# Order of the first loads, fewer warm-up matmuls, weights split one by one, and reciprocals issued by ScalarE in a two-layer transformer kernel

## Chip, cores and metric

The kernel runs as one program on the 8 cores of one Trainium2 chip. No core sends anything to another: each reads its own layout of the inputs and writes the 256 tokens that it owns. Time is device time of one execution in microseconds (us), that of the slowest core.

## What is computed

Two transformer layers on x of 2 x 1024 tokens and 256 features. Each has an attention part and an expert part, and each part is fed by a layer norm that is scaled and shifted by a modulation vector made from c:

```python
mod = (silu(c) @ wmod).reshape(2, 6, 1, 256)      # sa, ca, ga, sb, cb, gb
h = layernorm(x) * (1 + ca) + sa
x = x + ga * attention(h)                          # ga, gb kept at least 0.25 in size
h = layernorm(x) * (1 + cb) + sb
x = x + gb * experts(h)
```

The attention of the first layer goes through latents of 64 values, c_q and c_kv, from which the heads are made:

```python
c_kv, c_q = x @ W_DKV + b_DKV, x @ W_DQ + b_DQ
k_c, v_c, q_c = c_kv @ W_UK + b_UK, c_kv @ W_UV + b_UV, c_q @ W_UQ + b_UQ
k_r, q_r = (x @ W_KR + b_KR) * pe, (x @ W_QR + b_QR) * pe      # shared by the 16 heads
scores = einsum("bhsd,bhtd->bhst", cat(q_c, q_r), cat(k_c, k_r)) / sqrt(16)
ctx = einsum("bhst,bhtd->bhsd", softmax(scores), v_c);  out = ctx @ W_O + b_O
```

Its expert part has 32 experts of 96 hidden values, of which the 8 with the largest softmax weight count per token, normalised to sum 1. The second layer has linear attention with elu + 1 features and 8 experts, 2 per token, beside a shared one.

## The kernel before

Every core computes the first layer for all 1024 tokens of its batch entry and the second for its own 256. Tokens lie in eight tiles of 128, x[:, 0:8, :], and in two chunks of 512. All engines run instruction streams written out by hand, joined by semaphores; an engine that waits holds everything behind it in its own stream.

**The head.** SyncE issues the loads in one row (lines 354 to 367): first half of x, cT, the first third of the first layer's modulation weights, second half of x, the latent weights wd, b81 and the rotary table pe81, the three up weights wuq, wuk and wuv with one semaphore ld_up, the other modulation weights, bd and bd8. TensorE starts with 26 matmuls on zeros (keep_clock, line 906, called in line 909), which write a bank that nobody reads, and then makes the modulation columns (line 816) from the load ld_mod[0]. VectorE takes the statistics of the first half of x (line 1326), normalises it (line 1353), copies the modulation columns, and does the same with the second half. TensorE transposes each half (line 825), and ScalarE writes it scaled and shifted as hT (line 573). From hT TensorE makes the latents of queries and of keys for both chunks (line 831), four in all; VectorE adds bias and table (line 1365), ScalarE casts to float16 (line 598), and VectorE makes the low half of each (line 1370), counted in lat_lo.

GpSimd fills the tile vals, waits for the second half of x, issues three small loads (gw0, gw1, bq, line 461), waits for all three up weights (ld_up), and splits each into a high and a low float16 part (lines 465 and 467, up_split counts six). Then come small constants. TensorE waits for up_split 6 and lat_lo, and projects the first group of heads for both chunks (line 839); with that begins the row of maxima.

**The maxima and the attention.** A maximum (line 885) is a pair of matmuls whose result VectorE reduces (line 1391); it gives the largest score of each row, which is taken off before the exponential. The first 16 stand in a row, with projections and values (lines 851, 857) between them; the values, from m == 2 on, are the first to read the third up weight wuv, and the other modulation weights are first read at m == 9. The remaining maxima are spread over 64 steps of scores (line 958), exponentials (ScalarE, line 705) and values (line 972). The row sums of the softmax come out of the value matmul.

**The first layer's experts.** They run in 2 x 24 rounds tau: 24 tiles of 128 hidden values for either chunk. A round is gate and up (line 1158, twelve matmuls of 512 columns), SiLU by ScalarE (line 751), two products by VectorE (lines 1660, 1681), a cast to float16 by ScalarE (line 744), a low half by VectorE (line 1551), and two rounds later the down projection (line 1231). Beside the rounds of the first chunk the attention of the second chunk is finished, by a calendar of rounds (RECIP1 = 1, SPREAD1 = 5, OUT1 = 9, ...): VectorE inverts the row sums and cuts them into three bfloat16 parts, six steps at two per round in rounds 1 to 3 (reciprocal_part, lines 1405 to 1411), the last of which raises rsum_ready; load_reciprocals of SyncE (line 385) brings the parts to the tile rT by three DMAs; and in round 5 TensorE waits for them (ld_rT[1]) and spreads them over the head columns (line 978). SyncE's stream in this stretch loads the routing weights wbc of each round from round 4 on (line 448); the reciprocals stand in it ahead of round 7. GpSimd at the same time loads the expert weights in pairs of tiles, 768 KB each (line 518), and splits them (lines 528, 532).

## Time and profile before

| | us |
|---|---|
| median of 3 runs (lowest, highest) | 523.16 (521.9, 524.58) |
| profiled execution, device time | 522.71 |
| its span on the slowest core, core 1 | 520.8 |
| its spans on all cores | 516.7 to 520.8 |
| TensorE busy with matmuls on core 1 | 499.2 (96%) |
| VectorE, ScalarE, GpSimd busy | 365.0, 269.5, 178.3 |

A span runs from a core's first to its last instruction; the device time is longer by what lies around it. Times in the rows below are microseconds from the start of the core's span. In a timeline, a row is a group of like instructions in a run: start, length, engine, line, operation, destination and sources with their shapes, count, and in brackets the idle time of the engine just before, with what ended it. Matmul ends are modelled, so the lengths of neighbouring rows can overlap. A trailing q, as in SPq, marks the engine's DMA-issuing stream. PEclk is the granted clock of TensorE, 1.00 being 2.4 GHz and 0.50 being 1.2 GHz.

### The profile page before, as it was taken

The page shows a single profiled execution, that of the slowest core. Times are in us where ns is not written, and L with a number is a line of the kernel's source. Part 1 is how long each engine was busy: PE and PEld are TensorE (multiplying, and loading weights), DVE is VectorE, ACT ScalarE, POOL GpSimd, SP SyncE. Part 2 cuts the span into 40 slices and gives each one's busy share as a digit, 9 for nine tenths or more (in the row PEclk, how much of TensorE's full clock was granted, in tenths as well). Part 3 has the DMA queues.
Part 4 walks back from the last instruction along what each step waited for, and adds up shares of the span by engine and source line. Part 5 has one row for each costly group of instructions (what it writes and reads, how often), then busy time and mean ns, then how long its engine had stood idle before and what let it go on. Part 6 is the DMA issues. An engine that isn't in the chain of part 4 may idle for free.

```text
span 520.8 us, 7926 instructions; the slowest of 8 cores (516.7 to 520.8 us)
## 1 busy us (share of the span) xinstructions
PE 499.2 (96%) x2938; PEld 234.7 (45%) x2938; DVE 365.0 (70%) x595; ACT 269.5 (52%) x493; POOL 178.3 (34%) x297
## 2 busy tenths in 40 slices
PE   8899999999999999999979999999999999998896
PEld 4333222222222222532535666656665565655574
DVE  4697988989999997355746459986758356475644
ACT  3664677878787777488312234443343244234431
POOL 2614930000000547769992019999103000000000
PEclk9999999999999999999989999999999999999999
DMA  7651828200000031213554113634222112100000
GB/s 188 219 127 32 195 83 194 50 0 2 1 3 1 5 123 46 97 42 121 159 165 134 42 60 102 187 116 148 96 66 91 62 42 63 39 1 0 2 1 20
DMA packets 19447, 40.71 MB, mean 78 GB/s; under 512 B 4906, under 2 KB 6875, under 8 KB 19278
## 3 DMA queue, kind: packets, MB, share of 16 engines
q1 hardware_dynamic: 16082, 24.26, 17.0%
q0 software_dynamic: 3168, 15.89, 9.4%
q8 instruction: 23, 0.38, 0.3%
q14 instruction: 14, 0.11, 0.1%
q10 hardware_dynamic: 160, 0.07, 0.1%
HBM read 33.37 MB, written 0.39 MB: 65 GB/s over the span
## 4 chain that ended last, share of the span: by engine, by line
PE 76%; DVE 11%; ACT 4%; DMA 3%; issue 3%; SPq 1%; POOL 1%; DVEq 0%
PE psum L1158 24%; PE psum L1231 11%; PE psum L958 11%; PE psum L972 10%; PE psum L885 7%; DVE mpart L1391 3%; PE psum L982 3%; ACT shared L705 2%; DMA stage<-in_wuv 2%; PE psum L1111 2%; PE psum L839 2%; PE psum L906 1%; DVE arena L1681 1%; DMA wt_place<-sparts 1%; DVE shared L1660 1%
## 5 line engine op out<-in xcount | busy, mean ns | idle before, releaser
L1391 DVE TENSOR_REDUCE mpart<-psum 128x2 f16<-128x1024 f32 x128 | 150.7, 1220 | 14.7 <-PE psum L885 13.3
L705 ACT ACTIVATE shared<-psum 128x512 f32<-128x512 f32 x256 | 137.2, 601 | 40.4 <-PE psum L958 39.6
L1158 PE MATMUL psum<-arena 128*128 128x512 f16 (+1 forms) x720 | 153.9, 360 | 0.9 <-DVE arena L1662 0.9
L751 ACT ACTIVATE shared<-psum 128x512 f32<-128x512 f32 (+1 forms) x60 | 33.1, 554 | 139.4 <-PE psum L1158 139.4
L1158 PEld LDWEIGHTS psum<-arena 128*128 128x128 f16 x720 | 70.1, 98 | 60.9 <-issue 2.8
L1660 DVE TENSOR_TENSOR shared<-psum,shared 128x512 f32<-128x512 f32 (+1 forms) x56 | 36.5, 652 | 86.2 <-PE psum L1158 82.5
L528 POOL CAST arena<-stage 128x256 f16<-128x256 f32 x114 | 44.7, 437 | 144.4 <-PE psum L972 111.9
L958 PE MATMUL psum<-arena 97*128 97x512 f16 x256 | 82.0, 386 | 1.7 <-ACT shared L705 1.3
L532 POOL TENSOR_TENSOR arena<-stage,arena 128x256 f16<-128x256 f32 x114 | 82.4, 752 | 1.6
L1231 PE MATMUL psum<-arena,shared 128*128 128x256 f16 x648 | 81.1, 274 | 1.1 <-DVE shared L1551 0.9
L1231 PEld LDWEIGHTS psum<-arena,shared 128*128 128x128 f16 x648 | 62.6, 98 | 20.6 <-DVE shared L1551 2.1
L972 PE MATMUL psum<-shared,arena 128*32 128x512 f32 x512 | 68.2, 605 | 0.9 <-ACT shared L705 0.7
L958 PEld LDWEIGHTS psum<-arena 97*128 97x128 f16 x256 | 20.6, 97 | 77.6 <-ACT shared L705 57.4
L885 PE MATMUL psum<-arena 32*128 32x512 f16 x256 | 49.2, 384 | 1.5 <-DVE mpart L1391 1.4
L1551 DVE TENSOR_TENSOR shared<-arena,shared 128x512 f16<-128x512 f32 (+1 forms) x60 | 43.7, 728 | 2.0 <-ACT shared L744 1.9
L744 ACT ACTIVATE shared<-arena 128x512 f16<-128x512 f32 (+1 forms) x60 | 34.8, 580 | 7.8 <-DVE arena L1681 7.4
L1681 DVE TENSOR_TENSOR arena<-wbc,shared 128x512 f32<-128x512 f32 x44 | 37.3, 848 | 0.0
L885 PEld LDWEIGHTS psum<-arena 32*128 32x128 f16 x256 | 11.9, 90 | 44.9 <-DVE mpart L1391 22.2
L906 PE MATMUL psum<-arena 128*128 128x512 f16 (+1 forms) x74 | 20.2, 414 | 1.4 <-DVE arena L1320 1.4
L972 PEld LDWEIGHTS psum<-shared,arena 128*32 128x32 f32 x512 | 10.1, 108 | 17.9 <-ACT shared L705 14.2
L982 PE MATMUL psum<-wsel,arena 128*128 128x256 f32 x64 | 15.3, 382 | 0.7 <-DVE arena L1441 0.6
L518 POOL DMA_DIRECT2D stage<-in_w_moe x19 | 10.8, 570 | 9.4 <-POOL arena L532 5.0
(178 smaller groups left out, 370.3 us busy)
## 6 DMA issues: line engine op xcount, KB each, us to landing
stage<-in_w_moe POOLq DMA_DIRECT2D x19, 768.0 KB, 5.4
arena<-arena SPq DMA_DIRECT2D x48, 128.0 KB, 2.9
wbc<-routing_d SPq DMA_DIRECT2D x29, 192.0 KB, 2.8
wbc<-routing_d SPq DMA_DIRECT2D x30, 128.0 KB, 2.9
wbc<-routing_d SPq DMA_DIRECT2D x29, 64.0 KB, 2.6
arena<-in_wmod SPq DMA_DIRECT2D x1, 1536.0 KB, 14.8
x<-in_x SPq DMA_DIRECT2D x2, 512.0 KB, 7.0
arena<-in_wmod SPq DMA_DIRECT2D x1, 1024.0 KB, 11.8
```

Of the source, the lines that this page charges most:

```text
L528: ins = v.tensor_copy(w_h[:, k, o], src[:, k, o])
L532: ins = v.tensor_tensor(w_l[:, k, o], src[:, k, o], w_h[:, k, o], ALU.subtract)
L705: nc.scalar.activation(probs[:, r % 2, i, :], bank[slot_bank(score_slot(h, r, i))], ACT.Exp, scale=DH ** -0.5).then_inc(exp_done, 1)
L885: ins = mm(ps[:, o * CH:(o + 1) * CH], srcq[rows, g, 0, q * CH + t * P:q * CH + (t + 1) * P], srck[rows, g, 0, kh * CH:(kh + 1) * CH], sta ...
L958: mm(bank[slot_bank(slot)], kst[0:97, g, i, r * P:(r + 1) * P], qst[0:97, g, i, q * CH:(q + 1) * CH], start=True, stop=True).then_inc(s_re ...
L972: ins = mm(bank[3][32 * i:32 * i + 32, :], vals[:, r, c:c + 32], probs[:, r % 2, i, :], start=(r == 0), stop=(r == NT - 1))
L1158: ins = mm(bank[b][:, 0:w], W[:, j, wh, o:o + P], h[:, k, cols], start=(n == 0), stop=(n == len(terms) - 1))
L1231: ins = mm(bank[t // 2][:, (t % 2) * D:(t % 2 + 1) * D], act_h[:, tau % 4, t * P:(t + 1) * P], W[:, jw, wh, 2 * D:3 * D], start=(j == 0 an ...
L1391: v.tensor_reduce(mpart[:, h % 2, kh, t * HG + 2 * j:t * HG + 2 * j + 2], ps.rearrange("p (o s) -> p o s", o=2), AX.X, ALU.max).then_inc(m ...
L1551: v.tensor_tensor(alo[:, tau % 4, 0:w], wgu[:, tau % 2, 0:w], ahi[:, tau % 4, 0:w], ALU.subtract).then_inc(s["a_ready"], 1)
L1660: v.tensor_tensor(gu[:, e, 0:w], bank[4][:, 0:w], sil[:, e, 0:w], ALU.mult).then_inc(s["u_read"], 1)
L1681: v.tensor_tensor(wgu[:, e, 0:w], weight, gu[:, e, 0:w], ALU.mult).then_inc(s["wgu_done"], 1)
```

## The change

SyncE waits for the first half of x before it issues the second half, and with it every load behind. The three up weights get a semaphore each; GpSimd splits each as soon as it has landed, and TensorE waits for four split steps ahead of the projections and for all six ahead of the first values. The head has 21 fillers instead of 26. In the experts VectorE does three reciprocal steps a round, in rounds 1 and 2; and for the second chunk ScalarE, in its round 3, waits for the parts and issues the three DMAs, instead of SyncE. For the first chunk SyncE still does.

```diff
@@ SyncE, loads
             sp.dma_start(wmod[:, 0, :, 0:2 * D], a["wmod0"][:, :, 0:2 * D]).then_inc(ld_mod[0], 16)
+            sp.wait_ge(ld_x[0], 16)
             sp.dma_start(x[:, CT:NT, :], a["x"][CH:S, :].rearrange("(n p) d -> p n d", p=P)).then_inc(ld_x[1], 16)
...
-            for dst, src in ((up32[0], a["wuq"]), (up32[1], a["wuk"]), (up32[2], a["wuv"])):
-                sp.dma_start(dst, src).then_inc(ld_up, 16)
+            for k, w in enumerate(("wuq", "wuk", "wuv")):
+                sp.dma_start(up32[k], a[w]).then_inc(ld_up[k], 16)
@@ SyncE, load_reciprocals
-            def load_reciprocals(c):
-                sp.wait_ge(rsum_ready, c + 1)
+            def load_reciprocals():
+                sp.wait_ge(rsum_ready, 1)
                 for k in range(3):
-                    sp.dma_start(rT[k * H:(k + 1) * H, c, :], sparts[:, c, k, :]).then_inc(ld_rT[c], 16)
+                    sp.dma_start(rT[k * H:(k + 1) * H, 0, :], sparts[:, 0, k, :]).then_inc(ld_rT[0], 16)
...
-                if tau == BY_TABLE + AHEAD:
-                    load_reciprocals(1)
@@ GpSimd
-            pool.wait_ge(ld_up, 3 * 16)
             for k in range(3):
+                pool.wait_ge(ld_up[k], 16)
                 v.tensor_copy(up16[k][:, 0, :], up32[k]).then_inc(up_split, 1)
@@ ScalarE, first layer's experts
+                        if tau == RECIP1 + 2:
+                            act.wait_ge(rsum_ready, 2)
+                            for k in range(3):
+                                act.dma_start(rT[k * H:(k + 1) * H, 1, :],
+                                              sparts[:, 1, k, :]).then_inc(ld_rT[1], 16)
@@ TensorE
-            keep_clock(hhi[:, 0, :], 7, 26)
+            keep_clock(hhi[:, 0, :], 7, 21)
...
-            pe.wait_ge(up_split, 6)
+            pe.wait_ge(up_split, 4)
...
                 if m == 2:
                     pe.wait_ge(lo_done, 2)
+                    pe.wait_ge(up_split, 6)
                     project_values(SIDE_A, 0, (0, 1))
@@ VectorE, second_chunk
-                    if RECIP1 <= tau < RECIP1 + 3:
-                        for o in range(2):
-                            reciprocal_part(1, 2 * (tau - RECIP1) + o)
+                    if RECIP1 <= tau < RECIP1 + 2:
+                        for o in range(3):
+                            reciprocal_part(1, 3 * (tau - RECIP1) + o)
```

## Rows read from the trace of the kernel before

**Rows 1.** Cores: span and mean granted TensorE clock of each core.

```profile
core 0: 516.7 us, clock 1.000
core 1: 520.8 us, clock 0.997
```

**Rows 2.** Core 1, chain that ended last, 0 to 60: start, length, what.

```profile
2.50 0.58 SPq L358
...
7.69 10.04 DMA stage<-in_wuv
```

**Rows 3.** Core 1, timeline of TensorE in the head.

```profile
11.90 1.46 PE L906 MATMUL psum<-arena 128*128 128x512 f16 x6
...
15.61 1.09 PE L825 MATMUL psum<-ident,arena 128*128 128x128 f32 x8 [0.37 <-DVE arena L1353]
...
22.90 0.82 PE L839 MATMUL psum<-arena 81*128 81x512 f16 x3 [0.97 <-POOL stage L467]
...
25.59 0.39 PE L885 MATMUL psum<-arena 32*128 32x512 f16 x4
```

**Rows 4.** Core 2, timeline of TensorE in the head.

```profile
9.16 1.84 PE L816 MATMUL psum<-sc,arena 128*128 128x1 f32 x16
...
16.07 5.62 PE L831 MATMUL psum<-arena,stage 128*81 128x512 f32 x12
...
24.67 0.40 PE L885 MATMUL psum<-arena 32*128 32x512 f16 x4
```

**Rows 5.** Core 6, timeline of TensorE in the head.

```profile
26.39 0.39 PE L885 MATMUL psum<-arena 32*128 32x512 f16 x4
```

**Rows 6.** Core 1, timeline of TensorE in the first expert rounds.

```profile
247.21 0.39 PE L1049 MATMUL psum<-idb,prob 128*96 128x128 bf16 x4
...
268.18 0.39 PE L978 MATMUL psum<-wt_place,arena 48*128 48x512 bf16 x1 [3.26 <-DMA wt_place<-sparts]
268.50 2.70 PE L1158 MATMUL psum<-arena 128*128 128x512 f16 x6
```

**Rows 7.** Core 6, timeline of TensorE in the first expert rounds.

```profile
248.23 0.39 PE L1049 MATMUL psum<-idb,prob 128*96 128x128 bf16 x4
```

**Rows 8.** Core 1, windows: busy per engine, PEclk, DMA share, GB/s at the end.

```profile
262.00:264.00 2.00, 2.00 (x17) 1.50 (x16) 1.58 (x2) 0.17 (x1) 2.00 (x6) 1.00 0.32 57
...
268.00:270.00 2.00, 1.82 (x5) 0.66 (x6) 0.00 (x0) 0.00 (x0) 1.70 (x5) 0.65 0.04 13
```

**Rows 9.** Core 0, timeline of TensorE in the first expert rounds.

```profile
265.75 0.39 PE L978 MATMUL psum<-wt_place,arena 48*128 48x512 bf16 x1 [1.79 <-DMA wt_place<-sparts]
```

**Rows 10.** Core 1, timeline of VectorE in the first expert rounds.

```profile
257.05 0.56 DVE L1407 TENSOR_TENSOR sums<-sums,sparts 128x64 f32<-128x64 f32 x1
...
260.49 0.71 DVE L1407 TENSOR_TENSOR sums<-sums,sparts 128x64 f32<-128x64 f32 x1
261.24 0.20 DVE L1411 CAST sparts<-sums 128x64 bf16<-128x64 f32 x1
```

**Rows 11.** Core 1, timeline of SyncE's issues in the first expert rounds.

```profile
261.46 1.91 SPq L385 DMA_DIRECT2D wt_place<-sparts  x3
```

**Rows 12.** Core 1, timeline of ScalarE in the first expert rounds.

```profile
261.06 0.60 ACT L751 ACTIVATE shared<-psum 128x512 f32<-128x512 f32 x1 [3.00 <-PE psum L1158]
```

**Rows 13.** Core 1, instructions of line 385, then landings of line 518.

```profile
L385 SPq DMA_DIRECT2D wt_place<-sparts x6: 584/602/632, 171.4 to 262.8; - x6
...
DMA to landing us min/median/max: 1.8/3.4/5.4
...
DMA to landing us min/median/max: 4.6/5.4/12.4
```

**Rows 14.** Core 1, timeline of GpSimd in the head.

```profile
21.70 0.39 POOL L465 CAST stage<-stage 81x256 f16<-81x256 f32 x1
```

**Rows 15.** Core 1, timeline of VectorE in the head.

```profile
5.49 1.41 DVE L1326 BATCH_NORM_STATS2 st<-x 128x6 f32<-128x256 f32 x4 [4.09 <-DMA x<-in_x]
...
11.78 1.41 DVE L1326 BATCH_NORM_STATS2 st<-x 128x6 f32<-128x256 f32 x4 [0.23 <-DMA x<-in_x]
```

**Rows 16.** Core 3, timeline of TensorE in the head.

```profile
16.82 5.39 PE L831 MATMUL psum<-arena,stage 128*81 128x512 f32 x12
```

More of the change, by code:

```diff
@@ L226, in build @@
         ld_c, ld_ident, ld_const, ld_gw = sem("ld_c"), sem("ld_ident"), sem("ld_const"), sem("ld_gw")
-        ld_wd, ld_pe, ld_up = sem("ld_wd"), sem("ld_pe"), sem("ld_up")
+        ld_wd, ld_pe, ld_up = sem("ld_wd"), sem("ld_pe"), [sem(f"ld_up{k}") for k in range(3)]
         ld_minus = [sem(f"ld_minus{k}") for k in range(2)]
@@ L415, in _ @@
             load_max_row(5)
-            load_reciprocals(0)
+            load_reciprocals()
             for h in range(6, HALVES):
```

## The prediction

> **What bounds the kernel now.** I read the cores first, since the time is that of the slowest one [rows 1]: core 1 ends at 520.8 us with a mean granted clock of 0.997, core 0 at 516.7 us with 1.000. So 4.1 us separate two cores that run the same program. The profiled execution took 522.71 us, 1.91 us more than its longest span, and the median of the three runs is 523.16 us, 0.45 us above it. The chain that ended last is TensorE work nearly throughout; what matters is where it leaves TensorE. It does so twice beside the lines that this change touches.
>
> The first place is the head. The chain runs through SyncE's row of load issues and waits 10.04 us for the last up weight (wuv), so until 17.73 [rows 2]; GpSimd then splits all three weights, and TensorE, idle for 0.97 us, starts the first projection at 22.90 and the first maximum (line 885) at 25.59 [rows 3]. That moment I call H; it is 26.39 on core 6 and 24.67 on core 2, the core that did not wait for GpSimd there [rows 4, 5]. H is carried to the end one for one: the first router transpose (line 1049) comes 221.62 us after H on core 1 (25.59 to 247.21) and 221.84 us after it on core 6 (26.39 to 248.23) [rows 3, 5 to 7].
>
> The second place is the sixth expert round of the first layer. TensorE stands for 3.26 us until 268.18, for the reciprocals rT of the second chunk [rows 6]. And it costs more than itself: in 268 to 270 the granted clock averages 0.65, between its two levels of 2.4 and 1.2 GHz, and six matmuls of 512 columns, which take 1.46 us elsewhere, take 2.70 us [rows 3, 6, 8]. Core 0 waits 1.79 us at the same place [rows 9]. From the start of that matmul to the end of the span core 0 needs 516.7 - 265.75 = 250.95 us, core 1 520.8 - 268.18 = 252.62 us: the lower clock after the wait is worth 1.67 us.
>
> So with neither wait nor clock loss a core's span is H + 221.62 + (268.18 - 247.21 - 3.26 = 17.71) + 250.95 = **H + 490.28 us**. With the H of core 1 and its two losses this gives 520.8 again.
>
> **Part 1, the reciprocals.** Before, the six VectorE steps sit two to a round and the last ends at 261.44; SyncE issues the three DMAs in 1.91 us from 261.46 [rows 10, 11]. Now three steps sit in a round. The third step, 0.56 us, goes to the round before and pushes the next one by that much; the second round starts its three at about 257.6, and they cost 0.2 to 0.71 us each, 0.6 to 2.1 us together [rows 10]; with 1.5 us the parts are ready at 259.1 rather than 261.4. VectorE's own later work is pushed by about 0.8 us in that round; SiLU of the next round, for which it waits, runs at 261.06 anyway [rows 12], so this is hidden.
>
> ScalarE waits for the parts and issues the three DMAs itself. No row shows three such issues on ScalarE; by SyncE's, 1.91 us, they end at 261.0. Behind them in its queue stands the SiLU of 261.06: cost 0 to 0.2 us, and I take 0; if the parts came a microsecond later, that would fall on the SiLU and then on TensorE in part. The last DMA is issued at about 260.4, against 262.8. For its landing the rows give 1.8 to 5.4 us [rows 13]. The long ones began as the next expert weight load started to move: in 262 to 264 the DMA engines are busy only 0.32 of the time, and the landings came after [rows 8]. Issued 2.4 us earlier, the three DMAs meet that gap, so I take the short end with a little of the old load's tail: 262.5 to 263.5. TensorE wants them at 268.18 - 3.26 = 264.92. The wait goes whole, 3.26 us, and with it the 1.67 us of clock; next late would be nothing that these rows show. SyncE loses the three issues; the routing loads behind them move up, and no row shows TensorE waiting for those. **Worth 4.9 us on core 1, 1.8 us on core 0.**
>
> The Trainium skill (DMA: Bandwidth & Descriptors, Issuing engines are not separate DMA queues) holds that DMAs of all issuing engines run on the same 16 DMA engines and interleave, and another queue saves issue time only. By that rule ScalarE's queue brings nothing by itself. It is the second rival below; the sum above rests on when the engines are idle, not on whose queue it is.
>
> **Part 2, the up weights one by one.** GpSimd waits for all three until 17.73 and begins the third weight at 21.70, so two weights take it 4.0 us, 2.0 each [rows 2, 14]; TensorE wanted the projection 0.97 us before 22.90. With a semaphore for each weight the first two are split as they land, and TensorE waits for four counts instead of six; even if the second weight landed only at 17.7, it would be split at 19.7, with TensorE in the latents until 22.90 - 0.97 = 21.93 [rows 3]. The third is wanted two maxima after H. So the split leaves the path. Next late are the latents: behind the last one follow a sum, a cast and a low half before the fourth projection half can start. Core 2 shows this case already: its last latent ends at 16.07 + 5.62 = 21.69 and its H is 24.67, so 2.98 us later. Core 1 then has H = 24.91, and core 3, whose last latent ends latest (16.82 + 5.39 = 22.21), 25.19 [rows 16].
>
> **Part 3, x and the fillers.** On core 1 the second half of x is issued at 2.50 and wakes VectorE at 11.78 [rows 2, 15]; 3.83 us later TensorE transposes (15.61), and the latents end 6.32 us after that (21.93) [rows 3]. Now SyncE waits for the first half, and behind that wait stand x's second half and every later load. The first half has landed at about 5.4, as it wakes VectorE at 5.49 [rows 15], 4.7 us after its issue at the start; the later loads are then issued about 3 us later than before. GpSimd's gate loads stand behind x's second half too, ahead of its splits, and take it less than 2 us; the modulation loads at the end of the row are read only after the ninth maximum. The unknown is the landing. At best the second half takes what the first took alone, 4.7 us, and lands at 10.2, 1.5 us earlier, because wd, the up weights and wmod no longer move beside it; at worst, short of a rival, the DMA engines never run dry and it lands as before, at 11.7. I take 10.9, near the middle. The modulation weights' first part lands earlier for the same reason, and the five fillers fewer give 5 x 1.46/6 = 1.2 us [rows 3]: on core 2 TensorE is free for the modulation at 8.0 instead of 9.16 [rows 4]. From the modulation the latents end 21.69 - 9.16 = 12.5 us later on that core, whose second half of x did not hold it up, so at 20.5, or after x at 10.9 + 0.1 + 10.15 = 21.15; the later counts. Worth 0.8 us on core 1, 0 to 1.3 in bounds. The price of fewer fillers, if the load is late, is idle time of up to 1 us ahead of the modulation, shorter than any idleness after which these rows show a lower clock. On core 3 the same 0.7 us gives **H = 25.19 - 0.7 = 24.5**, my value for the slowest core, with 23.7 to 25.4 as bounds.
>
> **The sum.** 490.28 + 24.5 = 514.8 us of span, 516.7 us with the 1.91 us around it, against 522.71. The median shown is 0.45 us higher; part of its scatter is the wait that goes, so I add 0.3: **517.0 us**.
>
> **The rivals.** *First, x gains nothing.* If the engines work the queue in order, the second half never held up what was ahead of it, and delaying it brings nothing; then only the split counts, H = 25.2 and the time is 490.3 + 25.2 + 1.9 + 0.3 = 517.7. The Trainium skill (same page, Queues, rings and completion order) says that on each DMA engine descriptors are consumed in ring order, which is this rival. For it speaks that x's second half lands after the modulation weights; against it that 9.2 us is long for 512 KB where the first 512 KB took 4.7. Chance 0.22.
>
> *Second, rT is still late.* If the three DMAs again need 5.4 us, the last lands at 260.4 + 5.4 = 265.8, TensorE waits 0.9 us, too short for the clock by core 0's row: 517.9. Chance 0.15. This is also what the skill's rule on issuing engines gives.
>
> *Third, loads take as long from their issue as before.* x then lands at 5.5 + 9.2 = 14.7, the latents end at 24.9, H is 27.9, and the time is 490.3 + 27.9 + 1.9 + 0.3 = 520.4, the gain of the reciprocals less the loss of the head. Against it: the queue ahead of x is by then nearly empty. Chance 0.08.
>
> *Fourth, slower than before.* The expert weight loads show landings of up to 12.4 us [rows 13]. If rT on ScalarE's queue stood behind such a load in each DMA engine and took as long, it would land at 272.8, TensorE would wait 7.9 us and lose the 1.67 us of clock, and the time would be 526.6. It decides from a landing of about 8.9 us on, where the wait has eaten both gains; the longest of the six seen is 5.4. Chance 0.03.
>
> **How the numbers follow.** The forecast has 0.50, the rivals 0.22, 0.15, 0.08 and 0.03, and 0.02 is for what I don't see. A measurement of this kernel can tell about 0.5% from no change, so 520.5 is the bound of faster. Forecast and the first two rivals lie between 490.3 + 23.7 + 1.9 = 515.9 and 490.3 + 25.4 + 0.9 + 1.9 + 0.45 = 519.0 (both rivals at once). The three runs scatter by 1.3 us to either side of their median; half of that, 0.65 us, goes on both ends: 515.2 to 519.6. The third rival lies on the bound and is split over faster and same. Faster 0.93, same 0.04, slower 0.03.
>
> **What would show it.** No wait of line 978 for sparts, and a granted clock of 1.00 on every core in 260 to 275: part 1 right. Line 839 starting on the heels of line 831 with no idle time from GpSimd, and H 2.98 us after the last latent: part 2. The second statistics at 10.5 to 11.3 on all cores: part 3; at 11.8, the first rival; at 14 and later, the third. Spans that equal H + 490.3 on all cores would show the sum. It would be wrong if ScalarE's SiLU after the issues started well past 261 less the head's gain, if TensorE's clock fell in the head, or if something in the 221.6 us after H were no longer carried by H.

## Result: a third of the forecast gain

The changed kernel takes 521.99 us, the median of 20 runs, against 523.76 us for the kernel before on the same chip. The ratio is 0.9958 with a 95% interval of 0.9942 to 0.9975. The forecast was 517.0 us (515.2 to 519.6), so the time lies above the range, and the gain of 0.4% is inside the 0.5% that I had set as the edge of "same". Executions in which the cores of one die show a lower clock and a longer span than the others (2 of the 20, 3 of the 20 before) are left out of the ratios and of the core spans below. The profiled execution took 521.66 us, with these spans, by core:

```profile
core 0: 516.8 us, clock 0.999
core 1: 519.8 us, clock 0.992
...
core 7: 517.9 us, clock 0.995
```

The forecast wanted 514.8 us of the slowest; no core of the eight is below 515.9. Five moments of each core's timeline split its span: H (first maximum, now line 889), the first router transpose (now line 1054), the first spread (now line 982) without its wait, that wait, and the end. Means over the eight cores of the two profiled executions, worked out from those timelines:

| part | before | after |
|---|---|---|
| start to H | 25.28 | 25.37 |
| H to router transpose | 221.68 | 222.07 |
| router transpose to spread, less the wait | 17.71 | 17.97 |
| the wait for rT | 2.23 | 1.10 |
| spread to end | 252.05 | 250.95 |
| span | 518.95 | 517.46 |

So the wait halved, the clock loss behind it is gone (five cores had it before), nothing else got shorter, and the stretch ahead of the spread grew by 0.26 us. The timeline of TensorE on core 0 in the expert rounds, after (columns as in [rows 6]):

```profile
247.34 0.39 PE L1054 MATMUL psum<-idb,prob 128*96 128x128 bf16 x4
...
255.57 2.86 PE L1163 MATMUL psum<-arena 128*128 128x512 f16 x12
...
265.93 0.39 PE L982 MATMUL psum<-wt_place,arena 48*128 48x512 bf16 x1 [0.63 <-DMA wt_place<-sparts]
266.24 1.47 PE L1163 MATMUL psum<-arena 128*128 128x512 f16 x6
```

This answers to [rows 6, 9]: the wait was 1.79 us here and is 0.63; on core 2 it is 1.98, the longest of the eight. The six matmuls behind it take 1.47 us, the full-clock value. Why the wait stayed is in two other streams of the same core. First VectorE, which answers to [rows 10]:

```profile
254.36 1.81 DVE L1412 TENSOR_TENSOR sums<-sums,sparts 128x64 f32<-128x64 f32 x1
...
258.26 0.69 DVE L1414 CAST sparts<-sums 128x64 bf16<-128x64 f32 x1
258.98 0.62 DVE L1412 TENSOR_TENSOR sums<-sums,sparts 128x64 f32<-128x64 f32 x1
259.64 0.56 DVE L1416 CAST sparts<-sums 128x64 bf16<-128x64 f32 x1
```

and GpSimd, whose line 517 is the weight load that was line 518:

```profile
254.34 2.11 POOL L527 CAST arena<-stage 128x256 f16<-128x256 f32 x6
256.52 4.26 POOL L531 TENSOR_TENSOR arena<-stage,arena 128x256 f16<-128x256 f32 x6
261.07 0.57 POOL L517 DMA_DIRECT2D stage<-in_w_moe  x1 [0.30 <-POOL arena L531]
```

The third step takes 1.81 us, not 0.56, beside GpSimd's casts. The parts are ready at 260.2, 12.9 us after the router transpose, where the forecast had 259.1 on core 1's clock, 11.9 after it. ScalarE issues from 260.23 (these rows answer to [rows 11, 12]):

```profile
260.23 2.00 ACTq L761 DMA_DIRECT2D wt_place<-sparts  x3
262.33 0.60 ACT L750 ACTIVATE shared<-psum 128x512 f32<-128x512 f32 x1 [3.33 <-DVE arena L1686]
```

and of the three transfers the view of line 761 says, first on core 0, then on core 2:

```profile
L761 ACTq DMA_DIRECT2D wt_place<-sparts x3: 615/621/700, 260.2 to 261.6; - x3
...
DMA to landing us min/median/max: 1.9/4.3/4.6
...
DMA to landing us min/median/max: 3.2/5.0/5.6
```

On core 0 the first transfer lands in 1.9 us, the others in 4.3 and more. GpSimd's weight load of 768 KB goes out at 261.07; the second transfer was issued 0.1 us ahead of it, the third 0.5 us behind it.

In the head the second half of x is issued at 6.34 on core 1 and wakes VectorE at 12.31, later than before ([rows 15]: 11.78). VectorE of core 1, then TensorE of core 7:

```profile
12.31 1.40 DVE L1331 BATCH_NORM_STATS2 st<-x 128x6 f32<-128x256 f32 x4 [1.68 <-DMA x<-in_x]
```

```profile
6.80 0.81 PE L910 MATMUL psum<-arena 128*128 128x512 f16 x3
9.07 1.92 PE L820 MATMUL psum<-sc,arena 128*128 128x1 f32 x16 [1.46 <-DMA arena<-in_wmod]
10.85 1.58 PE L829 MATMUL psum<-ident,arena 128*128 128x128 f32 x8
12.22 2.67 PE L910 MATMUL psum<-arena 128*128 128x512 f16 x6
...
26.17 0.39 PE L889 MATMUL psum<-arena 32*128 32x512 f16 x4
```

On core 7 TensorE runs out of fillers, stands for 1.46 us, and then six filler matmuls take 2.67 us where [rows 3] has 1.46. Its mean granted clock in 9 to 20 us is 0.84; that of core 7 before was 1.00. Core 1, the slowest, lost its time elsewhere, in the attention. TensorE and then the windows (columns as in [rows 8]):

```profile
77.24 0.39 PE L962 MATMUL psum<-arena 97*128 97x512 f16 x1 [0.72 <-ACT shared L704]
...
77.92 1.94 PE L976 MATMUL psum<-shared,arena 128*32 128x512 f32 x8
```

```profile
76.00:78.00 2.00, 1.28 (x9) 0.29 (x13) 1.80 (x2) 1.41 (x3) 0.16 (x1) 0.94 0.01 2
78.00:80.00 2.00, 2.00 (x9) 0.23 (x9) 1.22 (x1) 0.65 (x2) 0.99 (x2) 0.50 0.52 106
```

The clock falls to its lower level right behind a short wait for ScalarE. Core 1 needs 224.67 us from H to the router transpose, 3.0 more than core 0's 221.66.

### The profile page after: what moved, and what is told of

Read it like the earlier page. It is cut to its first block, busy times and chain, and to the rows that moved or that the text cites. A ratio compares the mean times of both kernels' runs of the same rounds, so it can differ in the third digit from the quotient of the medians.

```text
span 519.8 us, 7917 instructions; the slowest of 8 cores (515.9 to 519.8 us)
## 1 busy us (share of the span) xinstructions
PE 500.2 (96%) x2933; PEld 233.8 (45%) x2933; DVE 366.0 (70%) x595; ACT 269.3 (52%) x493; POOL 178.7 (34%) x297
## 4 chain that ended last, share of the span: by engine, by line
PE 77%; DVE 12%; ACT 4%; DMA 3%; issue 3%; ACTq 0%; DVEq 0%
PE psum L1163 24%; PE psum L1236 11%; PE psum L962 11%; PE psum L976 10%; PE psum L889 7%; DVE mpart L1396 3%; PE psum L986 3%; ACT shared L704 2%; DMA x<-in_x 2%; PE psum L1116 2%; PE psum L843 1%; PE psum L910 1%; PE psum L835 1%; DVE arena L1686 1%; DVE arena L1358 1%
## 5 line engine op out<-in xcount | busy, mean ns | idle before, releaser
L1163 PE MATMUL psum<-arena 128*128 128x512 f16 (+1 forms) x720 | 152.7, 358 | 0.9 <-DVE arena L1667 0.9
L976 PE MATMUL psum<-shared,arena 128*32 128x512 f32 x512 | 69.9, 619 | 0.9 <-ACT shared L704 0.7
L1556 DVE TENSOR_TENSOR shared<-arena,shared 128x512 f16<-128x512 f32 (+1 forms) x60 | 41.9, 699 | 2.0 <-ACT shared L743 1.9
L889 PEld LDWEIGHTS psum<-arena 32*128 32x128 f16 x256 | 11.9, 91 | 45.7 <-DVE mpart L1396 23.1
L910 PE MATMUL psum<-arena 128*128 128x512 f16 (+1 forms) x69 | 19.3, 419 | 1.4 <-DVE arena L1325 1.4
L976 PEld LDWEIGHTS psum<-shared,arena 128*32 128x32 f32 x512 | 10.1, 109 | 18.1 <-ACT shared L704 14.5
L585 ACT ACTIVATE arena<-psum,mod 128x512 f16<-128x512 f32 (+1 forms) x12 | 8.1, 672 | 11.5 <-DVE arena L1462 7.5
```

Of the source, the lines that this page charges most:

```text
L889: ins = mm(ps[:, o * CH:(o + 1) * CH], srcq[rows, g, 0, q * CH + t * P:q * CH + (t + 1) * P], srck[rows, g, 0, kh * CH:(kh + 1) * CH], sta ...
L976: ins = mm(bank[3][32 * i:32 * i + 32, :], vals[:, r, c:c + 32], probs[:, r % 2, i, :], start=(r == 0), stop=(r == NT - 1))
L1163: ins = mm(bank[b][:, 0:w], W[:, j, wh, o:o + P], h[:, k, cols], start=(n == 0), stop=(n == len(terms) - 1))
L1556: v.tensor_tensor(alo[:, tau % 4, 0:w], wgu[:, tau % 2, 0:w], ahi[:, tau % 4, 0:w], ALU.subtract).then_inc(s["a_ready"], 1)
```

## Experiments

All times are in us. "Core span" is the mean over the eight cores and all executions that the comparison uses, with the value of the kernel before in the same comparison in brackets; the wait at the spread and H are from the one profiled execution of each kernel.

| kernel | ratio (95% interval) | core span | wait, mean | H, mean / largest |
|---|---|---|---|---|
| after | 0.9958 (0.9942 to 0.9975) | 517.5 | 1.10 | 25.37 / 26.17 |
| e1_recip_only | 0.9982 (0.9962 to 1.0003) | 518.2 (519.4) | 1.22 | 26.18 / 28.84 |
| e2_head_only | 0.9984 (0.9966 to 1.0003) | 519.2 (519.4) | 2.54 | 25.54 / 26.32 |
| e3_split_only | 1.0008 (0.9988 to 1.0029) | 519.1 (519.4) | 2.18 | 25.29 / 26.75 |
| e4_sp_issue | 0.9962 (0.9941 to 0.9984) | 517.5 (519.3) | 0.98 | 25.82 / 26.88 |
| e5_no_xwait | 0.9934 (0.9912 to 0.9955) | 517.3 (519.3) | 1.19 | 25.37 / 26.76 |
| e6_after_late | 0.9976 (0.9956 to 0.9995) | 519.0 (519.3) | 0 | 25.78 / 28.35 |
| e7_split_recip_late | 0.9992 (0.9975 to 1.0008) | 519.6 (519.3) | 0 | 25.33 / 26.76 |
| e8_spread_double | 0.9897 (0.9881 to 0.9913) | 515.7 (519.65) | 0 | 25.46 / 26.17 |
| e9_filled_wait | 0.9974 (0.9956 to 0.9991) | 518.8 (519.65) | 0.33 | 25.19 / 26.18 |
| e10_recip_2_4 | 0.9938 (0.9913 to 0.9963) | 516.4 (519.65) | 0 | 25.86 / 28.35 |
| e11_gpsimd_after_xhat | 0.9946 (0.9928 to 0.9964) | 517.5 (519.65) | 1.06 | 25.53 / 26.60 |
| e12_all_mended | 0.9923 (0.9904 to 0.9942) | 515.8 (519.4) | 0 | 25.34 / 26.82 |
| e13_after_26_fillers | 0.9961 (0.9945 to 0.9978) | 518.0 (519.4) | 1.04 | 25.23 / 26.69 |

The ratios of e1, e2, e3 and e7 do not exclude 1. The core span averages over eight cores and scatters less: with a standard error of 0.1 to 0.2 us for each kernel, a difference of two core spans from the same comparison is known to about 0.4 us. Between comparisons, which ran on other chips, the kernel before itself differs by up to 0.4 us.

### One part at a time: e1, e2, e3

e1 is the change without its head: one semaphore for the up weights, 26 fillers, no wait for x.

> Only the reciprocals' part of the change: three steps a round, the three DMAs issued by ScalarE; loads, fillers and up weights as before. Theory A (the reciprocals carry the gain, but the third step is stretched to about 1.8 us beside GpSimd's casts and the DMAs need over 4 us to land): line 982 still waits 0.6 to 2.0 us on all cores, the clock stays at 1.00 there, and the ratio to before is 0.995 to 0.997, as for the whole change. Theory B (the lower clock that followed the long wait only moves to another place): ratio 0.999 to 1.001. The prediction's own step (wait gone whole) would give 0.991.

e2 is the head alone:

```diff
+            sp.wait_ge(ld_x[0], 16)
...
-            keep_clock(hhi[:, 0, :], 7, 26)
+            keep_clock(hhi[:, 0, :], 7, 21)
...
+                pool.wait_ge(ld_up[k], 16)
...
-            pe.wait_ge(up_split, 6)
+            pe.wait_ge(up_split, 4)
```

> Only the head's part: second half of x and later loads after the first half, 21 fillers, up weights split one by one; reciprocals as before. Theory A (delaying x gives back what the split brings): the first maximum starts at 24.6 to 26.2 over the cores, mean 25.3 as before, second half of x lands 4.9 to 7.5 us after its issue, and the ratio is 0.998 to 1.001. Theory B (the head is worth 1.9 us, as the prediction had it): mean start of the first maximum 24.3, ratio 0.996. The long wait at the reciprocals is back in both.

e3 is e2 without the first three lines: only the split of the up weights.

> Only the up weights split as they land, with TensorE waiting for four counts; x and later loads issued at once, 26 fillers, reciprocals as before. Theory A: the first maximum starts 2.98 us after the end of the last latent on every core, 24.1 to 25.2, mean 24.7 against 25.3 before, ratio 0.998 to 0.999. Theory B (the split is hidden anyway, another wait takes its place): mean stays at 25.3, ratio 1.000.

The reciprocals bring 1.2 us of core span, the head 0.1, the split alone 0.3; the last two are less than a comparison resolves. Together e1 and e2 bring 1.3 us, the whole change about 1.9; the 0.6 us between them is hardly more than the scatter, and no run explains it. In e1 the wait is already that of the full change, so the head has no part in it. In e2 and e3 H is 2.97 to 3.01 us behind the last latent on all 16 cores, after at most 3.05: the split does leave the path. What it protects from shows on core 4 of e1, where the up weights come late, in TensorE's timeline:

```profile
24.79 0.82 PE L842 MATMUL psum<-arena 81*128 81x512 f16 x3 [1.97 <-POOL stage L465]
...
28.84 0.61 PE L888 MATMUL psum<-arena 32*128 32x512 f16 x4
```

### Who issues, and the wait for x: e4, e5

e4 gives the three DMAs back to SyncE, with three steps in a round as after:

```diff
-                            act.wait_ge(rsum_ready, 2)
-                            for k in range(3):
-                                act.dma_start(rT[k * H:(k + 1) * H, 1, :],
...
+                if tau == BY_TABLE + AHEAD:
+                    load_reciprocals(1)
```

> The whole change but one thing: SyncE issues the three reciprocal DMAs, as before, after its six routing loads; VectorE still does three steps a round. Theory A (the time is in the third step and in the landing, not in whose queue it is): line 982 waits 0.6 to 2.0 us, mean 1.1 as with ScalarE, mean core span 517.5 us. Theory B (ScalarE's queue is what brought the DMAs forward): mean wait over 2 us, mean core span over 518.5 us, close to before's 519.4.

e5 is the full change with one line fewer:

```diff
-            sp.wait_ge(ld_x[0], 16)
```

> The whole change without SyncE's wait: second half of x and later loads issued at once; 21 fillers, split and reciprocals as changed. Theory A (the wait neither brings nor costs much): mean start of the first maximum 25.3 us, mean core span 517.5 us, within 0.4. Theory B (the wait is worth what the reciprocals alone lacked, 0.7 us): mean core span 518.2 us. The prediction's step (0.7 us on the slowest core) would also show as 518.2.

SyncE's issue gives the same wait (mean 0.98 against 1.10) and the same core span. So the gain of part 1 comes from the parts being ready earlier, and none that these runs resolve from the queue. This agrees with the Trainium skill (DMA: Bandwidth & Descriptors, Issuing engines are not separate DMA queues), by which another queue saves issue time only. e5 is no slower than the full change. With the wait for x the second half lands at a mean of 11.3 over the eight cores, without it at 11.5, before at 11.2; one core differs from another by up to 2 us. The wait buys nothing that these runs resolve.

### A round later: e6, e7

Both move the spread, and what follows it, one round back (e7 without the wait for x and with 26 fillers):

```diff
-RECIP1, SPREAD1, OUT1, SD1, TR1, LOGITS1, EXP1, WT1 = 1, 5, 9, 13, 16, 18, 19, 23
+RECIP1, SPREAD1, OUT1, SD1, TR1, LOGITS1, EXP1, WT1 = 1, 6, 10, 14, 17, 19, 20, 23
```

> The whole change, and the second chunk's spread, output projection, transposes and router one round later (6, 10, 14, 17, 19, 20 in place of 5, 9, 13, 16, 18, 19). Theory A (what is left at the reciprocals is a late landing only): no wait at line 982, mean core span 1.1 us lower than the change's 517.5, so 516.4, slowest core 518.5, ratio to before 0.9935. Theory B (half clock and the waits of the second chunk only move with it): mean core span 517.2 to 518, ratio 0.996.

> As the run before it, but without SyncE's wait for the first half of x: loads at once, 21 fillers, split, reciprocals, second chunk one round later. Theory A: the same as that run within 0.4 us of mean core span (516.4). Theory B (the wait is worth 0.7 us): 517.1.

The wait for rT is gone on all cores, and a new one stands at the end of the calendar, on core 0 of e6, and alike on the seven others and in e7:

```profile
348.92 0.61 PE L1062 MATMUL psum<-ident,prob 128*32 128x128 f32 x4 [2.07 <-DVE prob L1513]
```

The routing weights of the second chunk (EXP1 + 2) are now computed in the round before TensorE wants them (WT1 = 23). That costs 2.1 us and, on one core of e6 and four of e7, the clock behind it (spread to end 249.3 on most cores, about 251.0 on those, where e8 has 247). In core span e6 is 1.5 us worse than the full change, e7 2.3 us worse than e5.

### Only the spread later: e8

e8 starts from e5 and moves the four spreads into three rounds, so that everything behind stays; the waits of the later spreads and the places of VectorE's normalise follow the same table:

```diff
-                    n = tau - SPREAD1
-                    if 0 <= n < G:
...
-                        spread(1, n, 6 + n % 2)
...
+        SPREADS = {6: ((0, 6), (1, 7)), 7: ((2, 5),), 8: ((3, 6),)}
+                    for n, b in SPREADS.get(tau, ()):
...
+                        spread(1, n, b)
```

> The full change without SyncE's wait for x, and the spread of the reciprocals begun a round later: rounds 6, 6, 7, 8 on banks 6, 7, 5, 6 in place of rounds 5, 6, 7, 8 on banks 6 and 7, with the output projections where they were. Nothing is left out of the computation. Theory A (the landing of the three small DMAs, 4.3 to 5.0 us behind a GpSimd weight load, is what is left of the wait, and a round of 4.3 us covers it): no idle time of TensorE at the spread, none moved to the output projection or to the router rows, time from the spread's place to the end unchanged, mean core span 1.1 us below that of the same kernel with the spread in round 5 (517.28), so 516.2, and a ratio to before of about 0.991. Theory B (the wait is slack that is met again later, as when every due round was moved by one): the mean core span stays at 517.3 and idle time of about 1 us appears ahead of the output projection or the router rows.

```profile
269.14 0.60 PE L982 MATMUL psum<-wt_place,arena 48*128 48x512 bf16 x2
273.68 0.39 PE L982 MATMUL psum<-wt_place,arena 48*128 48x512 bf16 x1
```

These rows of core 1 have no idle time in brackets, and from 264 to 400 TensorE has no idle time above 0.15 us on any of the eight cores. Core span 515.7, 3.95 below the kernel before: theory A. That is 1.6 us below e5, or 2.0 with each taken against the kernel before of its own comparison, where 1.1 was expected; in the profiled executions 1.2 of it is the wait and 0.25 lies in the stretch with the spreads, two of which now share a round; the rest is open. This is the best of all versions, at 518.82 us (median of 5, against 524.76).

### The price of the lower clock: e9

e9 is the kernel before with eight matmuls ahead of the wait:

```diff
                         if n == 0:
+                            pe.wait_ge(wT_ready, 2)
+                            keep_clock(hhi[:, 0, :], 6, 8)
                             pe.wait_ge(ld_rT[1], 48)
```

> The kernel before with eight warm-up matmuls of 512 columns (8 x 0.22 = 1.8 us) between the sixth round's gate matmuls and the wait for rT, written to a bank that the spread overwrites. The wait keeps its end, only its idle part is filled. Theory A (idle time of 2.3 us and more at that wait costs 1.67 us more by the lower clock behind it): no core shows a lower clock in the 4 us behind the wait, time from the spread to the end is 250.95 on all cores where five of eight had 252.6, and the mean core span falls by 5/8 x 1.67 = 1.0 us to 518.3. Theory B (the lower clock falls somewhere or other in a run whatever is idle here): mean core span 519.3 as before, and the drops move elsewhere.

```profile
265.36 1.89 PE L906 MATMUL psum<-arena 128*128 128x512 f16 x8
267.98 0.39 PE L978 MATMUL psum<-wt_place,arena 48*128 48x512 bf16 x1 [0.72 <-DMA wt_place<-sparts]
268.30 1.47 PE L1158 MATMUL psum<-arena 128*128 128x512 f16 x6
```

This is core 2. From the spread to the end all eight cores need 250.9 to 251.0 us; core span 518.8, 0.9 below before, where 1.0 was expected. So the 1.67 us of my sum was a real price of the idle time, on the cores that lost the clock. The length of that idle time does not decide which do: before, core 6 had waited 1.80 us and lost it (252.65 us from the spread to the end), core 0 had waited 1.79 us and kept it (250.97); so the 2.3 us of the expectation is no bound.

### Where the third step stands: e10

```diff
-                        for o in range(3):
-                            reciprocal_part(1, 3 * (tau - RECIP1) + o)
+                        for o in ((0, 1), (2, 3, 4, 5))[tau - RECIP1]:
+                            reciprocal_part(1, o)
```

> The full change with VectorE's six reciprocal steps set two in round 1 and four in round 2, in place of three and three. Theory A (the third step cost 1.81 us and not 0.56 because GpSimd's weight casts run beside it; out of round 1 it costs its 0.56 to 0.62): all three subtractions take 0.56 to 0.7 us, the parts are ready 12.1 us after the first router transpose in place of 12.9, the wait at the spread falls from a mean of 1.10 to about 0.4 us, the stretch from the router transpose to the spread is 17.71 again without the wait, and the mean core span is 516.6. Theory B (the slow stretch belongs to the time and hits whatever VectorE operation runs then, here the low half of round 2, so nothing is gained by the move): parts ready 12.9 us after the transpose or later, wait 1.1, mean core span 517.5.

VectorE and the landings of line 761, core 0:

```profile
255.57 1.68 DVE L1556 TENSOR_TENSOR shared<-arena,shared 128x512 f16<-128x512 f32 x1
257.17 0.68 DVE L1686 TENSOR_TENSOR arena<-psum,shared 128x512 f32<-128x512 f32 x1
257.77 0.56 DVE L1412 TENSOR_TENSOR sums<-sums,sparts 128x64 f32<-128x64 f32 x1
```

```profile
DMA to landing us min/median/max: 3.1/3.4/3.7
```

Both theories have their part. The slow stretch does stay with the time, as B says: it now hits the low half of line 1556, 1.68 us. But that adds nothing on the way to the parts: they are ready 12.25 us after the router transpose instead of 12.88. More came of it than A expected: no wait on any core, where 0.4 was left. GpSimd's weight load also goes out later, 14.28 us after the transpose instead of 13.75 (all cores within 0.1 of each), and the three issues, from 12.28 to 14.28, are now ahead of it: the longest landing of the eight cores is 3.7 us, after it was 4.5 to 5.6. The stretch from router transpose to spread takes 17.64 us. Core span 516.4, 1.1 below the full change and 3.25 below the kernel before of its own comparison.

### The stretched normalisation: e11

```diff
+            pool.wait_ge(xh_ready, NT)
             for k in range(3):
                 pool.wait_ge(ld_up[k], 16)
```

> The full change without SyncE's wait for x, and with GpSimd waiting for the second half of the normalised x before it splits the first up weight. Theory A (VectorE's second normalisation takes 2.6 us and not 1.38 on some cores because GpSimd's splits now run beside it): it takes 1.38 us on all cores, the two splits that TensorE waits for still end by 19.5, H is 2.98 us behind the last latent on all cores, the largest H of the eight falls from 26.8 to about 25.6 and the mean slowest core from 519.2 to about 518.3. Theory B (the largest H is set by the landing of x or by the modulation weights): the normalisation is short, but mean and largest H stay at 25.4 and 26.8.

The base is e5. VectorE's second normalisation (now line 1358) takes 1.38 us on all eight cores; after, it took 2.65 and 2.62 on cores 0 and 7, and up to 3.90 in e10, each time beside GpSimd's split. But mean and largest H do not fall. The run can't price the stretch, for in the profiled execution of its base, e5, no core has it. On core 5 of e11 the row of TensorE is

```profile
9.49 1.92 PE L820 MATMUL psum<-sc,arena 128*128 128x1 f32 x16 [1.26 <-DMA arena<-in_wmod]
...
12.17 2.44 PE L910 MATMUL psum<-arena 128*128 128x512 f16 x6
```

and H is 26.60: here, as in e5, the late modulation weights and the clock behind them set the largest H, theory B.

The other profiled executions show what the stretch costs and what brings it. On core 0 after, VectorE and GpSimd have

```profile
13.68 2.65 DVE L1358 TENSOR_SCALAR arena<-x,mv,rs 128x256 f32<-128x256 f32 x4
```

```profile
14.35 0.61 POOL L464 CAST arena<-stage 81x512 f16<-81x512 f32 x1 [2.07 <-DMA stage<-in_wuq]
```

and the last latent ends 11.41 us after the second statistics began, where the cores of that execution without stretch or lower clock need 10.1 to 10.4: the loss goes through to H. The largest H of the kernels with the new split, 28.35 in e6 and in e10, is each time on the core whose normalisation took 3.9 us. It took over 2.5 us on 16 of 48 cores in the six kernels that have both the wait for x and the splits as the weights land, on 1 of 32 in the four with such splits but no wait (e3, e5, e7, e8), and on none of 24 in the three with the old split. So the split brings this cost, and the wait for x seems to bring it on more often; the latter is a count, not a test.

### All together, and the fillers alone: e12, e13

e12 is e8 with the edits of e10 and e11 and with 26 fillers; e13 is the changed kernel with

```diff
-            keep_clock(hhi[:, 0, :], 7, 21)
+            keep_clock(hhi[:, 0, :], 7, 26)
```

> Up weights split one by one but after the second normalisation, 26 warm-up matmuls and no wait for x, reciprocal steps two and four, ScalarE's issue, and the spreads in rounds 6, 6, 7, 8: the parts that the runs so far point to, in one kernel. Nothing is left out of the computation. Theory A (the wait, the slow subtraction and the lower clock in the head are separate costs that add): no wait at the spread, 0.3 us less between router transpose and spread than with three and three, and mean H 25.2 in place of 25.46, so a mean core span of 515.2 where the later spreads alone gave 515.70, and a ratio to before of 0.989. Theory B (with the wait gone by a whole round, the order of the steps is hidden, and fillers do not change when the modulation weights land): mean core span 515.7 and ratio 0.990, no difference from the later spreads alone.

> The kernel after the change with 26 warm-up matmuls in place of 21, nothing else. Theory A (with 21 fillers TensorE stands idle for 0.9 us and more ahead of the modulation on many cores, and the latents then end 14.12 us after the modulation begins where they end 12.53 us after it on cores without that idle time, as the clock falls in between): with 26 at most one or two cores of eight show such idle time, none falls in clock there, mean H goes from 25.4 to about 25.1 and largest H stays at or below 25.9 unless x lands late, and the mean core span falls by 0.3 us to 517.2. Theory B (the clock in the head falls whatever the number of fillers): as many cores at 14.12 us as with 21, mean H 25.4, mean core span 517.5 or, with the fillers in the way, more.

e12 gives 515.8, not 515.2: no gain over e8. One term came (router transpose to spread 21.54 in place of 21.81), but in its profiled execution three cores show the lower clock in 76 to 88 us, at 1.4 us each, and H is 25.34, not 25.2. e13 alone settles nothing: mean H falls by 0.14 us, the core span does not. The fillers show in all 15 profiled executions together: with 21 fillers (eight kernels) 26 of 64 cores have a granted clock below 0.97 in 9 to 20 us, with 26 fillers (seven kernels) 9 of 56. On most cores where the clock fell the latents end 14.12 us after the modulation's start, on undisturbed ones 12.53. By my estimate from these counts the five fillers cost (26/64 - 9/56) x 1.6 = 0.4 us of mean H. The kernels counted differ in other things too, so this is argued and not shown.

## Why the prediction was wrong

**The sum's frame held.** Core 1 after is forecast 514.8 + 0.98 (H 25.48, not 24.5) + 3.05 (224.67, not 221.62) + 0.25 (17.96, not 17.71) + 0.68 (wait) = 519.76, and its span is 519.8. Each miss has its place. The largest, 3.05, is a draw of this core (last paragraph of this section); in the mean over the cores, where it counts 0.4, the misses are the wait (1.10), the stretch before the spread (0.26) and H. There the sum gives 24.0 (latents before at 21.68 in the mean, + 2.98 - 0.7), measured are 25.37.

**Part 1, "The third step, 0.56 us".** Shown wrong: 1.81 us on every core. The low half behind it, which before ran beside the first casts, takes 0.75 us less than before, so of the 1.0 us by which the parts are late 0.5 comes from here; the three steps of the next round take 1.94 us where I had put 1.5, which is the rest. I took the price of the step from a row where GpSimd ran no casts ([rows 10], 257.05) and moved it to a time where it did. The profile of before had the warning, which I had not read, in VectorE's and GpSimd's timelines of core 1:

```profile
254.86 1.67 DVE L1551 TENSOR_TENSOR shared<-arena,shared 128x512 f16<-128x512 f32 x1
```

```profile
254.22 2.56 POOL L528 CAST arena<-stage 128x256 f16<-128x256 f32 x6
...
261.42 0.57 POOL L518 DMA_DIRECT2D stage<-in_w_moe  x1 [0.30 <-POOL arena L532]
```

The Trainium skill (SBUF — State Buffer, SBUF: two separate sides) has a VectorE operation with two SBUF inputs and a GpSimd operation that reads SBUF exclude one another for a whole instruction. The rows agree on the pairing (two SBUF inputs, 1.81 and 1.67 us beside casts), but the loss of 1.25 us is that of more than three casts of 0.35 us, not of one; the measured figure is the one to go by.

**"The three DMAs meet that gap, so I take the short end".** Wrong, from two sides. The parts came 1.0 us later than forecast, and the weight load that ended the gap came 0.5 us earlier (13.75 us after the router transpose, before 14.21), as GpSimd's casts took 2.11 us beside the small subtraction and 2.56 beside the large low half. So two of three transfers went beside the load, and TensorE waited 1.10 us in the mean where the prediction had none. The second rival named this wait (0.9 us, chance 0.15) with the landing of 5.4 us; measured are 1.10 us and 4.5 to 5.6. It was the case that came, for a reason that it did not name. e10 shows it from the other side: the parts 0.62 us earlier, the load 0.5 us later, and the wait is gone.

**"And with it the 1.67 us of clock".** Right on every core; e9 shows the price by itself. The rivals' "too short for the clock by core 0's row" rested on one row: core 6 of the same trace lost the clock after 1.80 us.

**"So this is hidden", of VectorE's later work.** Wrong by 0.25 us between transpose and spread: on core 0 TensorE loses 0.10 us inside the twelve matmuls at 255.57 (2.86 us for 2.76) and 0.14 ahead of the next one, both times for VectorE, whose products stand behind the third step. e10, without that step in round 1, has 17.64. The SiLU behind ScalarE's issues stands till 262.33, but no TensorE wait for it shows.

**Part 2.** Right as far as it goes: H comes 2.98 us behind the last latent. In the profiled execution of before GpSimd had been late by 0.6 us in the mean and 1.7 at most, in that of e9, whose head is the same, by 0.36 and 0.55. But mean H stayed where it was, for the latents now end 0.7 us later in the mean (22.37, before 21.68). Of this 0.4 is the lower clock on cores 4 and 7 and 0.16 the stretched normalisation of core 0 (that of core 7 hides behind its lower clock), which the prediction put at nothing: it gave GpSimd's splits a new time without asking what VectorE does then.

**Part 3, "I take 10.9, near the middle".** Wrong; the first rival (chance 0.22) had the landing right: x landed at 11.3 in the mean, before at 11.2, and e5 shows no worth of the wait. Issued 3 us later, it took 6 us in place of 9. That it stood behind the modulation weights both times, as this rival says, fits; no run separates it from other limits of the loads.

**"The price of fewer fillers ... is idle time, shorter than any idleness after which these rows show a lower clock".** Wrong. I took the rows' shortest idle time with a clock loss for a bound. After 1.46 us the clock fell in the head (cores 4 and 7), and it fell behind 0.7 us in the attention.

**"My value for the slowest core" and "In the 221.6 us after H".** I moved one profiled execution's cores and took them for fixed. Its 520.8 was a good one of before, which over the comparisons has a mean slowest core of 521.8 to 522.6. The place at 77 us has the idle time of 0.7 us before the change too (0.70 us on core 1), and in 11 of the 120 profiled cores the clock fell behind it (granted 0.86 in 76 to 88 us at 1.4 us, or 0.72 at 3.0 us), on none of the eight that I had read. The kernel's time takes the slowest of eight such draws. That core 1 drew 3.0 us in the profiled execution is chance, and so is that none of the eight cores before drew anything.

## What to carry to other kernels

Take the price of a step that is moved from what the neighbour engine does at its new time, not from the step's old row, and look who else shifts: here parts that came 1.0 us late met a bulk load of another engine that came 0.5 us early. A wait on a transfer is mended best by its reader: one round of slack that nothing behind pays for (e8, 1.6 us below e5) did more than every attempt to bring the transfer forward. For the slowest of eight cores add the draws of rare clock falls to the sum, and count them over all cores of all profiled executions at hand.

## What the runs showed of the hardware

Beside GpSimd's casts and splits VectorE's subtraction of two SBUF tiles goes from 0.56 to 1.81 us, the normalisation of four tiles with one SBUF tile as input from 1.38 to 2.65 and up to 3.90 us. Three small transfers from SBUF to SBUF land in 1.8 to 1.9 us undisturbed (those of the first chunk, on all cores of all 15 profiled executions). Those of the second chunk land in 1.8 to 3.8 us when they are issued 0.4 us and more ahead of a load of 768 KB (120 transfers), and in 3.7 to 5.9 when they are issued from 0.2 us ahead of it to 1.4 us behind it (240 transfers). At 77 us TensorE's clock fell to its lower level after 0.72 us of idle time on core 1 after, and stayed high after the same 0.72 us on core 0; at the spread before it fell on core 6 after 1.80 us and stayed high on core 0 after 1.79. So idle time alone does not decide; what does stays open.
